# Attention's wait for the values' weights moved to the first turned exponential, the second head's transfers put behind the first's, and the values made in adjacent steps

## What was changed

The values' halves of group g are made in steps 32g+22 and 32g+23 instead of 32g+22 and 32g+26. ScalarE's wait for the weights' split, and for the rest of the normalised input, stands before the first turned exponential (step 22) instead of before the first step; VectorE's is gone. The SyncE queue waits for head 0's transfers to land before it issues head 1's.

```diff
--- before.py
+++ after.py
@@ -1595,7 +1595,7 @@
 
     for g in range(NH // GROUP):
         for part in range(2):
-            if t == AT_PV + g * GROUP * BLK + part * (BLK // 2) - 2:
+            if t == AT_PV + g * GROUP * BLK + part - 2:
                 return g, part
     return None
 
@@ -1721,8 +1721,6 @@
         attention_round_xn(c, m, ch)
     act.wait_ge(sem["attn_load"], 2 * 16)
     act.eng.activation(m.wv_hi[:], m.wv_raw[:], ACT.Copy).then_inc(sem["at_wv_hi"])
-    act.wait_ge(sem["at_xn_lo"], NCH)
-    act.wait_ge(sem["at_wv_lo"], 1)
 
 
 def attention_rest_of_xn(c, m, ch):
@@ -1748,8 +1746,6 @@
         norm_finish(dve, c, 12 + ch, m.var_ps[ch], m.xn[:, COLS[ch]], m.inv[ch], m.sq[ch])
     for ch in range(2, NCH):
         attention_rest_of_xn(c, m, ch)
-    dve.wait_ge(sem["at_xn_lo"], NCH)
-    dve.wait_ge(sem["at_wv_lo"], 1)
 
 
 def fill_shift_rows(c, m):
@@ -1814,6 +1810,8 @@
     def move_parts(h):
         own, swapped = (tiles[h % SLOTS] for tiles in (m.qk, m.kq))
         done = sem[f"parts_move{h % 2}"]
+        if h == 1:
+            sp.wait_ge(sem["parts_move0"], 16 * PARTS)
         for part, event in ((HI, "at_qk_hi"), (LO, "at_qk_lo")):
             sp.wait_ge(sem[event], h + 1)
             sp.eng.dma_start(swapped[LOW, part, :].bitcast(F32), own[TOP, part, :].bitcast(F32)).then_inc(done, 16)
@@ -2174,6 +2172,8 @@
     def exps(h, blk):
         e = h * BLK + blk
         act.wait_ge(sem["at_turned_scores"], e + 1)
+        act.wait_ge(sem["at_xn_lo"], NCH)
+        act.wait_ge(sem["at_wv_lo"], 1)
         if e >= 2:
             act.wait_ge(sem["at_lo"], e - 2 + 1)
         act.eng.activation(m.e[e % 2][:], slot("turned_scores", h, blk)[:], ACT.Exp, scale=SCALE,
```

## The program it belongs to

```python
x = x + 0.5 * ffn(layernorm(x)); x = x + mamba(layernorm(x)); x = x + 0.5 * ffn(layernorm(x))
x = x + 0.5 * moe(layernorm(x)); x = x + attention(layernorm(x)); x = x + 0.5 * moe(layernorm(x))

# attention
q, k, v = split(x @ w_qkv.T)                    # to heads
dots = einsum('bhid,bhjd->bhij', q, k) * SCALE
m = softmax(dots)                               # first softmax, only its diagonal is used
diag = diagonal(m); mu = diag.mean(); sd = diag.std(ddof=1)
keep = abs((diag - mu) / sd) <= 1.5             # which tokens stay
valid = keep[:, None] & keep[None, :]
attn = softmax(where(valid, dots, -1e30)); attn = where(any(valid), attn, 0)
out = einsum('bhij,bhjd->bhid', attn, v) @ w_out.T + b_out
```

## Where the time went without the edit

| | us |
|---|---|
| median of 3 runs | 1895.53 (1892.8 to 1896.35) |
| profiled execution, its own time | 1897.05 |
| its span | 1895.6 |
| PE busy | 1777.5 (94%) |
| DVE busy | 1326.0 (70%) |
| ACT busy | 1148.9 (61%) |
| POOL busy | 1172.7 (62%) |
| mean granted TensorE clock | 0.991 |

### Its profile

How to read it: one execution, slowest core, us unless ns; L and a number is a source line. 1 busy time by engine, 2 the same in 40 slices (tenths; PEclk the granted TensorE clock), 3 DMA queues, 4 the chain that set the end, 5 groups by cost and what they waited for, 6 DMA issues and landing times. The chain is left out here.

```text
span 1895.6 us, 29863 instructions
## 1 busy us (share of the span) xinstructions
PE 1777.5 (94%) x11043; PEld 1212.1 (64%) x11043; DVE 1326.0 (70%) x2493; ACT 1148.9 (61%) x1715; POOL 1172.7 (62%) x660
## 2 busy tenths in 40 slices
PE   8998999888999897899999999999999999999888
PEld 5883444334785663577777777777677777765466
DVE  5627899996345764767777777777677767778676
ACT  6326777853435447676767676766667676753554
POOL 5541777874453551377677776776767777777354
PEclk9999999999999999999999999999999999999999
DMA  2000000000001004122221222121212121200100
GB/s 100 1 1 1 1 0 1 1 0 1 0 1 50 1 1 101 36 60 56 52 60 47 61 49 66 43 67 47 60 36 71 47 60 47 57 24 12 50 6 17
DMA packets 43665, 66.03 MB, mean 35 GB/s; under 512 B 24769, under 2 KB 26177, under 8 KB 43265
## 3 DMA queue, kind: packets, MB, share of 16 engines
q1 hardware_dynamic: 43056, 63.54, 13.0%
q10 hardware_dynamic: 432, 0.59, 0.1%
q0 software_dynamic: 32, 0.00, 0.0%
HBM read 29.05 MB, written 1.24 MB: 16 GB/s over the span
## 5 line engine op out<-in xcount | busy, mean ns | idle before, releaser
L2422 POOL TENSOR_TENSOR at_e_lo<-at_e,at_e_hi 128x1024 fp32r<-128x1024 f32 x256 | 613.0, 2394 | 308.8 <-DVE at_e_hi L2397 301.8
L2179 ACT ACTIVATE at_e<-at_ps,at_dropped 128x1024 f32<-128x1024 f32 x256 | 285.7, 1116 | 216.2 <-PE at_ps L1892 200.4
L2276 DVE CUSTOM_DVE_ANT_0 at_ps<-at_ps,at_mask 128x1024 f32<-128x1024 f32 x256 | 313.4, 1224 | 5.9 <-PE at_ps L2012 5.9
L2171 ACT ACTIVATE at_ps<-at_ps,at_neg_diag 128x1024 f32<-128x1024 f32 x256 | 278.5, 1088 | 42.2 <-DVE at_neg_diag L2267 41.9
L2397 DVE CAST at_e_hi<-at_e 128x1024 fp32r<-128x1024 f32 x256 | 228.5, 892 | 23.5 <-ACT at_e L2179 20.0
L1971 PE MATMUL at_ps<-at_kq,at_qk 64*128 64x512 f32 x768 | 222.0, 397 | 13.0 <-DMA at_kq<-at_qk 5.2
L2021 PE MATMUL at_ps<-at_qk,at_kq 64*128 64x512 f32 x768 | 225.1, 399 | 1.6 <-DVE at_row_max L2276 1.1
L1892 PE MATMUL at_pv_ps<-at_e_hi,at_v_hi 64*128 64x512 f32 x980 | 225.7, 453 | 0.3 <-issue 0.3
L2022 PE MATMUL at_ps<-at_kq,at_qk 64*128 64x512 f32 x768 | 225.0, 399 | 0.0
L1972 PE MATMUL at_ps<-at_qk,at_kq 64*128 64x512 f32 x768 | 222.2, 397 | 0.0
L1056 POOL TENSOR_TENSOR mb_work<-mb_work,mb_c 128x1024 f32<-128x1024 f32 x64 | 151.8, 2372 | 96.8 <-DVE mb_work L1025 96.7
(11 more groups left out here) (392 smaller groups left out, 4149.9 us busy)
## 6 DMA issues: line engine op xcount, KB each, us to landing
at_kq<-at_qk SPq DMA_DIRECT2D x128, 256.0 KB, 4.3
at_mask<-at_mask_dram SPq DMA_DIRECT2D x32, 256.0 KB, 3.6
at_recips<-at_recip_row SPq DMA_DIRECT2D x31, 256.0 KB, 4.4
ffn_h_raw<-in_h SPq DMA_DIRECT2D x2, 1024.0 KB, 7.3
at_head_w_raw<-in_w_qkv SPq DMA_DIRECT2D x32, 64.0 KB, 3.9
x<-in_x SPq DMA_DIRECT2D x4, 256.0 KB, 4.8
moe_gate_in<-in_gate_in SPq DMA_DIRECT2D x2, 512.0 KB, 3.9
moe_up_in<-in_up_in SPq DMA_DIRECT2D x2, 512.0 KB, 4.5
```

Of the source, the lines that this page charges most:

```text
L2171: act.eng.activation(ps[:], ps[:], ACT.Exp, scale=SCALE, bias=m.small["neg_diag"][s][:, blk:blk + 1], accum_out=m.small["sums"][s][:, blk: ...
L2179: act.eng.activation(m.e[e % 2][:], slot("turned_scores", h, blk)[:], ACT.Exp, scale=SCALE, bias=m.small["dropped"][h % SLOTS][:, blk:blk ...
L2276: dve.eng.tensor_tensor_reduce(out=ps[:], in0=ps[:], in1=m.mask[h % 2][:], scale=1.0, scalar=-BIG, op0=ALU.add, op1=ALU.max, accum_out=m.s ...
L2422: pool.eng.tensor_tensor(m.e_lo[e % 3][:], m.e[e % 2][:], m.e_hi[e % 3][:].bitcast(F32), ALU.subtract).then_inc(sem["at_lo"])
```

## Measured

About level: a run takes 0.3% less time than it did.

Over 20 runs each, the kernel took 1891.61 us (1888.92 to 1896.58) with the change and 1897.88 us (1892.8 to 1900.38) before. The ratio is 0.997 with a 95% interval of 0.9963 to 0.9978: 0.3% faster, 5.7 us of 1897.88 (4.2 to 7.0). The range of the prediction, 1884.0 to 1893.5 us, holds it.

The account below looks back on a forecast made before the run. The prediction took TensorE as the bound in the values' steps, with VectorE and ScalarE held back at attention's start. 1895.5 - 2.8 - 5.0 = 1887.7 us; it predicted 1888.0 us, range 1884.0 to 1893.5.

Parts of the forecast that it names:

- this part: Start of attention: VectorE's first diagonal no longer waits 2.85 us for `at_wv_lo`; some 2.8 us should reach the end.
- The wait that puts the second head's transfers behind the first's: Start of attention: the new order gives nothing; VectorE is busy until 732.59 anyway, head 1's parts are wanted later.
- the term for the values' steps: Steps making each four-head group's values: of TensorE's 6.9 us idle at the mask's transpose, about 5 us is kept.
- the reason for the new wait: Values' steps: the second half's rounding stands behind ScalarE's 1.02 us copy of the sums; about 5 of 6.9 us kept.
- The way to slower: Every group: ScalarE falls behind, TensorE waits 2.04 us for a copy and a rounding; 1902.1 us, chance of slower 0.07.

## Afterwards

### Why the prediction held, and where a step of it missed

The main cause of the faster time is the wait for the values' weights that left the start of attention; the values' steps gave about as much again, half of what was forecast for them. VectorE's first diagonal had stood idle 2.85 us for GpSimd's `at_wv_lo`, the rest of these weights, which neither it nor ScalarE's first exponential reads. With the wait removed from VectorE and put before the first turned exponential on ScalarE, the exponential follows the first rounding of queries and keys after 9.5 us instead of 12.5. With that part alone the kernel took 0.9990 of the time before (0.9981 to 0.9999). The Trainium skill, "PSUM — Partial Sum Buffer", section "Engine vs sequencer instructions", has VectorE's queue as strict FIFO; the trace agrees, since one wait for a foreign tile held an instruction that was ready for 2.85 us.

The prediction gave this part 2.8 us and had all of it reach the end. It was right in cause and in size at the start (3.0 us). Kept to the end were about 2.4 us: in all five traces with the start's waits changed, and in none of the three without, two later steps are 0.35 and 0.27 us longer, where VectorE stands idle for 0.23 and 0.18 us just before. What holds it there stays open.

The wait that puts the second head's transfers behind the first's was forecast to give nothing. Alone it took 1.0000 of the time before (0.9991 to 1.0009), and leaving it out of the whole change left attention, from the first rounding to the last turned exponential, at 1023.1 us in both traces. Right.

The step that missed is the term for the values' steps, the two halves of a group's values made one behind the other: "I keep about 5 us of the 6.9". It was mis-sized: the traces show about 2.5 us. The waits of the small transpose that turns the mask did go, as argued, and TensorE's listed wait behind the values went from 6.9 us to 2.0, which is just the 5 us of the forecast. But a listed wait isn't time. With the values' steps alone the kernel took 0.9996 of the time before (0.9987 to 1.0005), 2.5 us faster at most. Measured from step to step, a group gets 0.72 us back in the step that turns the mask, not 0.86; the step behind the second half is 0.45 us longer for a listed idle time of 0.28; and the values cost 0.10 us more where they now stand. 0.14 us a group is left, 1.0 over seven groups, and the first group, where the pipeline is being filled, adds 0.9. Another 0.5 to 0.8 us comes in one step that the prediction does not name: TensorE's wait for head 22's transfers is shorter in all five traces with the values' change (the step takes 3.70 to 4.08 us for 4.54 to 4.62), for a reason that stays open.

The prediction had named the reason for the new wait, ScalarE's copy of the sums ahead of the rounding. Rounding first instead took the wait for `at_v_lo` away but for one of 0.6 us and put 0.47 us a group on the weighing, which needs the copy; that kernel took 0.9985 of the time before (0.9976 to 0.9995) and was not faster than the whole change. So it is the two instructions of about 1.02 us in one step that cost, in either order. The way to slower, 2.04 us lost in each group, did not come: the loss was 0.45 us.

The sum came out too high: 2.8 + 5.0 = 7.8 us were forecast and 5.7 measured (4.2 to 7.0), 4.0 on a second chip (2.3 to 5.7). The range was wide enough to hold the time. The traces of the parts give 2.4 + 1.9 + about 0.6 = 4.9 us, within both intervals. The timed differences of the parts alone (1.9 and 0.8 us) come to 2.7, but their intervals reach to 3.6 and 2.5 us, so the runs do not show that the two do more together than apart.

The prediction said nothing of the granted clock in the last head and at attention's end. In eight profiles it was 0.83 and 0.77 at the lowest, 1.00 and 1.00 at the highest, and from the last turned exponential to the end took 140.7 to 143.4 us with no instruction changed in it. That is 1.5 us between the first two profiles, but not an effect of the change: the kernel with nothing but the wait on the second head's transfers had 1.00 and 0.89 as well, and over all timed executions the mean clock was 0.9894 before and 0.9896 to 0.9898 with the whole change, worth 0.2 to 0.3 us by the estimate from the timed runs (0.8 us for 0.001). The Trainium skill, "TensorE: Matmul & The Clock Gate", section "What's actually happening", has activity release the throttle; the trace fits, as the fall stands behind idle times of 2.18 and 0.98 us, but the same idle times came without a fall too. What decides it in one execution stays open.

### What to carry to other kernels

A wait set early in an engine's program for the sake of a later reader holds everything between; put it at the first instruction that reads the tile or its reused memory, and look at what the next instruction in line really needs. Where TensorE is the bound, don't count the idle time that a moved wait removes as gain: measure from step to step, since a wait costs more than its row where matmuls would have overlapped (0.45 us for 0.28), and work that leaves one crowded step enters another. Two results that TensorE wants at once from one engine can't both be early; swapping them moves the wait. And before a difference of 1 us between two profiles is explained, look whether it stands in every other profile with the change, and whether a profile without the change has it too.

### What the runs showed of the hardware

- The same pair of 128x512 output matmuls took 2.08 us in one trace and 1.12 us in another after the same 0.98 us of idle time. The granted clock in that 15 us stretch was 0.77 and 1.00. From the last turned exponential to the end the profiles differ by up to 2.7 us, as much as either part that is studied here.
- TensorE's matmul showed 0.28 us idle where the step grew by 0.45 us: matmuls of 0.39 us start 0.23 us apart when nothing is waited for, and the idle time is counted from the end of the one before.
- With the start's waits changed (VectorE's two gone), VectorE stood idle 0.23 and 0.18 us at two instructions some 150 and 850 us later, in each of the five traces with that change and in none of the three without. Why isn't shown.
- The part ahead of attention, the same instructions in every kernel, took 723.3 to 726.2 us over these profiles.
